# Moving W1 and p by 32 bytes in SBUF in a hypergraph convolution kernel

**Profiler page.** One profiled execution on the slowest core, in us unless ns is written; L12 is line 12 of the kernel. 1 busy time (PEld: TensorE's weight loads), 2 busy tenths in 40 slices (PEclk: granted clock), 3 DMA queues, 4 the chain that ended last, 5 costly groups with the idle time before them and its releaser, 6 DMA issues.

```text
span 353.9 us, 10522 instructions
## 1 busy us (share of the span) xinstructions
PE 334.7 (95%) x2844; PEld 330.1 (93%) x2844; DVE 330.8 (93%) x1082; ACT 247.5 (70%) x588; POOL 213.4 (60%) x268
## 2 busy tenths in 40 slices
PE   3789999999999999999999999999999999999982
PEld 2679999999999999999999999999999999999971
DVE  3899999999999999999999999999999999999984
ACT  4455677777777777777777777777777777777644
POOL 3756555567765555677555557765555677655420
PEclk9999999999999999999999999999999999999997
DMA  7532122433322323333232243322233333210002
GB/s 240 163 76 47 61 75 77 106 106 104 101 64 87 89 74 104 104 104 87 76 76 94 83 104 104 104 75 88 74 90 88 104 104 104 73 60 18 30 32 89
DMA packets 31582, 31.27 MB, mean 88 GB/s; under 512 B 17968, under 2 KB 18640, under 8 KB 31568
## 3 DMA queue, kind: packets, MB, share of 16 engines
q1 hardware_dynamic: 31568, 31.11, 30.9%
HBM read 18.78 MB, written 8.39 MB: 77 GB/s over the span
## 4 chain that ended last, share of the span: by engine, by line
PE 89%; DVE 6%; ACT 1%; issue 1%; DMA 1%; ACTq 0%; DVEq 0%
PE ys L438 16%; PE zr L412 16%; PE aps L394 8%; PE qs L455 8%; PE ys L443 8%; PE zr L417 8%; PE zr L426 7%; PE aps L377 4%; PE aps L379 4%; PE qs L460 4%; PE aps L399 4%; DMA adj_in<-in_adj_dram 1%; DVE r_lo L661 1%; DVE h L709 1%; DVE hb_lo L744 0%
## 5 line engine op out<-in xcount | busy, mean ns | idle before, releaser
L996 POOL TENSOR_TENSOR hb_hi<-ht,edge_inv 128x512 fp32r<-128x512 f32 x32 | 33.3, 1041 | 114.6 <-DVE edge_inv L731 114.6
L883 ACT ACTIVATE r<-v 128x512 f32<-128x512 f32 x64 | 40.5, 633 | 43.5 <-DVE v L579 43.5
L412 PE MATMUL zr<-w_hi,p_hi 128*128 128x256 f32 x256 | 64.5, 277 | 0.8 <-ACT p_hi L905 0.8
L412 PE MATMUL zr<-w_lo,p_hi 128*128 128x256 f32 x256 | 64.4, 276 | 0.0
L438 PE MATMUL ys<-w_hi,r_hi 128*128 128x256 f32 x256 | 61.8, 278 | 0.5 <-ACT r_hi L888 0.5
L438 PE MATMUL ys<-w_lo,r_hi 128*128 128x256 f32 x256 | 61.5, 277 | 0.0
L989 POOL TENSOR_TENSOR y_lo<-y,y_hi 128x256 fp32r<-128x256 f32 x64 | 46.6, 746 | 11.7 <-ACT y_hi L877 11.6
L417 PE MATMUL zr<-w_hi,p_lo 128*128 128x256 f32 x256 | 50.3, 278 | 0.0
L579 DVE SCALAR_TENSOR_TENSOR v<-zr,node_inv,b_all 128x512 f32<-128x512 f32 x64 | 47.4, 741 | 1.9 <-PE zr L417 1.4
L412 PEld LDWEIGHTS zr<-w_hi,p_hi 128*128 128x128 f32 x256 | 48.1, 188 | 0.9 <-issue 0.9
L438 PEld LDWEIGHTS ys<-w_hi,r_hi 128*128 128x128 f32 x256 | 48.1, 188 | 0.8 <-issue 0.8
(11 more groups left out here) (91 smaller groups left out, 991.1 us busy)
## 6 DMA issues: line engine op xcount, KB each, us to landing
adj_in<-in_adj_dram SPq DMA_DIRECT2D x32, 256.0 KB, 2.9
x_in<-in_x_dram SPq DMA_DIRECT2D x32, 256.0 KB, 2.7
out_dram<-out_sb SPq DMA_DIRECT2D x32, 256.0 KB, 2.0
w_in<-in_L_gnn_W_dram SPq DMA_DIRECT2D x2, 512.0 KB, 5.3
h_cols<-h SPq DMA_TRANSPOSE x30, 3.0
gamma_all<-in_L_gnn_gamma_dram SPq DMA_DIRECT2D x1, 256.0 KB, 5.9
b_all<-in_L_gnn_b_dram SPq DMA_DIRECT2D x1, 256.0 KB, 7.8
beta_all<-in_L_gnn_beta_dram SPq DMA_DIRECT2D x1, 256.0 KB, 8.1
```

Of the source, the lines that this page charges most:

```text
L412: pe.matmul(z_ps[t][:, cols], p_hi[:, k, at], w[:, k, cols], start=(k == 0 and w is w1_hi), stop=False)
L883: act.activation(r[:, t, :], v[:, t, :], ACT.Relu).then_inc(r_tile, 1)
```

**Old kernel.**

| what | value |
|---|---|
| measured time, median of 3 | 353.56 us (352.82 to 354.12) |
| profiled execution: time, span | 355.8 us, 353.9 us |
| TensorE matmuls busy | 334.7 us, 95%, 2844 instructions |
| TensorE weight loads busy | 330.1 us, 93% |
| VectorE busy | 330.8 us, 93% |
| ScalarE busy | 247.5 us, 70% |
| GpSimd busy | 213.4 us, 60% |
| granted TensorE clock | 0.994 of full speed |

**Task.**

```python
H  = (adj != 0)                       # incidence
w  = adj[:, 0, :]                     # edge weights: first row
Dn = 1 / (H @ w);  Be = 1 / H.sum(axis=nodes)
conv(x, W, b) = Dn * (H @ (Be * (H.T @ (x @ W.T)))) + b
h  = layer_norm(relu(conv(x, W1, b1)), gamma, beta)   # 256 -> 512
y  = conv(h, W2, b2) + x                              # 512 -> 256
out = layernorm(x + y)
```

**Change tried.** The declarations are put in another order; no other line differs. Counted from the declarations (sizes in bytes per partition, `eps` rounded up to 32), the starts are these, as remainders modulo 128:

| tensors | before | after |
|---|---|---|
| W1 (high, low) | 0 | 32 |
| p (high, low) | 64 | 96 |
| W2 (high, low) | 0 | 0 |
| r_hi, r_lo | 64 | 64 |
| hb, y | 32 | 32 |
| a, ht | 96 | 96 |
| x_hi, x_lo, r | 32 | 32 |

Within each stage of matmuls with 256 columns the weights start 64 bytes past the streamed operand, before and after. A seam is a place where the weights of a stage's first matmul do not start 64 bytes past what the stage ahead of it streamed. Leaving the transposes aside, two seams are 96 bytes modulo 128. Before, they lie between `hidden` and `aggregate_y` (0 to 96) and between `aggregate_x` and `project` (96 to 64). After, they lie between `aggregate_x` and `project` (96 to 64) and between `project` and `hidden` (0 to 96).

```diff
-        w1_hi = sb("w1_hi", [P, DT, DH], F32R)
-        w1_lo = sb("w1_lo", [P, DT, DH], F32R)
         w2_hi = sb("w2_hi", [P, HT_, DO], F32R)
         w2_lo = sb("w2_lo", [P, HT_, DO], F32R)
         fill32 = sb("fill32", [P, 8])
+        w1_hi = sb("w1_hi", [P, DT, DH], F32R)
+        w1_lo = sb("w1_lo", [P, DT, DH], F32R)
         hb_hi = sb("hb_hi", [P, ET, 2 * C], F32R)
         hb_lo = sb("hb_lo", [P, ET, C], F32R)
         y_hi = sb("y_hi", [P, CT, DO], F32R)
         y_lo = sb("y_lo", [P, CT, DO], F32R)
         fill64 = sb("fill64", [P, 8])
-        p_hi = sb("p_hi", [P, DT, C], F32R)
-        p_lo = sb("p_lo", [P, DT, C], F32R)
         r_hi = sb("r_hi", [P, HT_, C], F32R)
         r_lo = sb("r_lo", [P, HT_, C], F32R)
         fill96 = sb("fill96", [P, 8])
+        p_hi = sb("p_hi", [P, DT, C], F32R)
+        p_lo = sb("p_lo", [P, DT, C], F32R)
         a_hi = [sb(f"a_hi{j}", [P, CT, C], F32R) for j in range(2)]
```

**Effect.** New time over old: 1.0052, so slower.

The change makes the kernel slower: 355.96 us (median of 9 runs, 354.85 to 358.11) against 353.69 us (median of 9, 352.82 to 356.39). The ratio is 1.0052, with a 95% interval of 1.0027 to 1.0077, so about 1.8 us (0.0052 x 353.69). The profiled execution took 354.91 us, with a span of 353.1 us. That is shorter than the one profiled before (353.9 us) because single executions differ by more than the effect; the traces are therefore compared by the stages of their loops, not by their spans.

The account below looks back on a forecast made before the run. TensorE was taken to set the time, with 89% of the chain that ended last. 353.56 us plus 3.2 us for the slower first dense layer gave 356.8; the forecast was 356.7 us, range 351.4 to 358.0.

Parts of the forecast that it names:

- the layer's price: First dense layer: 24 matmuls slowed by 4.2 ns each, 0.10 us per image, 3.2 us over 32 images.
- the start itself sets the pace: First dense layer: operands starting 32 past a multiple of 64 run slow, so it loses 0.10 us per image.
- on the path in full: TensorE's loop: rows show no idle time, so the layer's whole 3.2 us over 32 images reaches the end.
- The way to the other side: y aggregation and build: pace is seam-started state; without seam both keep 113.3 ns, saving 3.0 us, 350.6 us; faster 0.22.
- The argument against it: y aggregation and build: their 20 slow matmuls never recovered in the rows, while the projection did; no size given.
- the 44 ns per image that were hoped for there: Build of A: the rival's saving of 8 x 5.5 ns, part of its 94 ns per image.

**Why the prediction was right about the time and wrong about the cause.**

**The outcome.** The forecast was 356.7 us, slower, by 0.10 us per image at the first dense layer. The kernel took 355.96 us, 1.0052 times the time before (1.0027 to 1.0077), and the layer went from 2.723 to 2.827 us per image in the traces. The direction and the layer's price were right. The price fitted because the layer went from the one to the other of two paces that the rows before already showed in other stages. That it was this layer that changed pace followed from a reason that does not hold, so this part was luck.

**The main cause, as the runs show it.** The 24 matmuls of the layer now run at the longer pace of TensorE's stream of weight loads and matmuls, about 118 ns from start to start where 113 ns was seen. Which of the two paces holds is not set by the layer's own addresses. It is a state that is handed on from stage to stage wherever the weights start 64 bytes past the stream ahead of them, and can change at a seam, where the distance is another (taken modulo 256 and signed). Before, the projection handed its shorter pace on to the layer (W2 at 0, p at 64), and the seam of +96 came only behind it, in front of the y aggregation. The change puts the seam of +96 in front of the layer (W2 at 0, p at 96): in all 28 images of the loop a projection of 2.72 to 2.74 us is followed by a layer of 2.82 to 2.83 us. The projection is fast in all of them, as it was before; the distance in front of it, -32, is the same in both kernels. With the seam of +96 gone from its front, the y aggregation inherits the longer pace from the layer, so it stays at 1.41 us; the build stays at 0.95 us. Nothing is won there in return for the 24 slow matmuls. With W2 and r moved so that the distance in front of the layer is 0, and W1 and p left where the change puts them, the layer took 2.74 us in each of the 14 images where the projection ahead was slow, and 2.83 us in the 15 where it was fast.

**The step that failed: "the start itself sets the pace".** The prediction put the slow pace down to operands that start 32 bytes past a multiple of 64. With every tensor moved on by 32 bytes, so that the layer starts at multiples of 64 again, the kernel took 355.82 us and the layer still 2.827 us. With W2 and r moved as well, and a distance of 64 in front of the layer, the same addresses of W1 and p gave 2.83 us in 18 images and 2.72 us in 10, always as the projection ahead. The starts were only in step with the seams in the trace before: in the loop each stage at a multiple of 64 lay behind a seam that leaves the shorter pace, or inherited it. The trace before also held the counterexamples. Early on, the layer at its old place, behind a slow projection, ran slow, and the y aggregation behind it, 32 past a multiple of 64, was fast after its first three matmuls:

```profile
30.25 0.28 PE L412 MATMUL zr<-w_hi,p_hi 128*128 128x256 f32 x1
...
33.08 0.28 PE L455 MATMUL qs<-y_hi,a_hi 128*128 128x256 f32 x1
...
34.46 0.28 PE L377 MATMUL aps<-hb_hi,ht 128*128 128x258 f32 x1
```

The layer took 2.83 us here and the aggregation 1.38. And the x aggregation, whose operands start 32 past a multiple of 64, ended at the shorter pace in 16 of 28 images of the loop and at the longer in 12.

**The way to the other side was half right.** It took the pace for a state that a seam starts, which is what was found. But it had the y aggregation and the build of A go fast once no seam lay in front of the aggregation. The aggregation inherits, and what it inherits from the layer is now slow. The argument against it, that these 20 matmuls never recovered in the rows shown, fits a state just as well: in the loop the slow aggregation stayed slow to its end. With a seam of 0 in front of the layer the y aggregation was fast, 1.36 us, behind each fast layer. The build was not: behind a fast aggregation it took 0.94 us, behind a slow one 0.95, so the 44 ns per image that were hoped for there did not exist.

**The second step that failed: "on the path in full".** The forecast took the whole 3.2 us for the end, because the rows of TensorE show no idle time in the middle. The layer's loss is 3.3 us (32 x 0.104), but an image grew by only 0.058 us, 1.9 us in all. There was a wait that the rows hide under the modelled end of the transposes of r: their row lasts 1.03 us, but the x aggregation starts 0.85 us after its beginning, and before the change it starts 0.21 us after VectorE ends the first half of `a_lo`, the low part of A, in all 25 images read. From the eighth transpose to the x aggregation it took 0.107 us on average before and 0.067 after, 1.3 us over 32 images, while the transposes themselves kept their 0.763 us. The x aggregation gave back another 0.009 us per image. So part of the loss went into a wait for VectorE. The term is read from the two traces; no run isolated it.

**What to carry to other kernels.**

Where weight loads and matmuls follow one another without a gap, read the pace of each stage from start to start, and compare stages of equal shape: a difference of 4 to 5 ns per matmul in one stage of 24 came to 3.3 us over 32 images here, nearly a per cent. Before a pace is put down to a tensor's own address, move everything by the same amount; if nothing changes, as here, it hangs on distances and on what ran ahead. A seam costs by what lies behind it: before the change the one that slows stood in front of the y aggregation, after it in front of the longer layer. None of the layouts tried was faster than the kernel before. And the busy share or a row without idle time does not prove that an engine never waits: where ends are modelled, compare the starts with the end of what the next stage reads.

**What the runs showed of the hardware.**

TensorE's stream at one granted clock (0.990 to 0.996 of full speed in the profiles compared here, the level of 2.4 GHz) has two lasting paces for the same 256-column matmul, 112 to 114 and 117 to 118 ns; with a distance of 96 inside the layer, when p alone was moved, there was a third, 120 ns. What a distance in front of a stage did, in images of the loop after the first 50 us:

| distance | seen at | effect |
|---|---|---|
| 64 | projection to layer and layer to y aggregation, W2 and r moved too | state handed on, 28 of 28 both times |
| +96 | projection to layer, the change | slow behind a fast stage, 28 of 28 |
| -32 | projection to layer, W2 at 96 and r at 160 with W1 and p as before the change | fast, 28 of 28, behind 17 fast and 11 slow |
| 0 | projection to layer, W2 at 96 and r at 160 with the change | turned, 29 of 29 |

The seam in front of the projection bears this out, by the pace at the end of each stage. At -32, in the kernel before, the projection was fast in 28 of 28 images, behind 16 fast and 12 slow x aggregations; at 0, with W2 and r moved too, it turned in 28 of 28; at 64, in both kernels with W2 at 96 and r at 160, it handed the state on in 28 of 28. All this holds for stages with a distance of 64 inside. With 32 inside, when W1 alone was moved, the layer was slow (2.83 us), yet the y aggregation behind it, at a distance of 64, was fast after three matmuls (1.38 us).

Behind -32 the first three matmuls are still slow where the stage ahead was fast (about 118 ns, then 113; all 17 images of the table's row and all 16 of the kernel before), and in some of the images where it was slow (8 of 11 and 5 of 12). +96 seems to turn the state as 0 does. It stood behind a slow stage of this kind only twice, both times before the loop had settled, and both times what followed was fast after three matmuls: the y aggregation at 33.08 us in the kernel before (1.38 us), and the layer at 27.71 us in the changed kernel with all tensors 32 bytes further on (2.74 us).

Both paces can be set beside a figure for a matmul by itself. By the Trainium skill, page "TensorE: Matmul & The Clock Gate", section "Back-to-back issue gap", the gap of a single isolated matmul at the full clock is the columns divided by 2.4 GHz plus 2.5 ns; an estimate from that figure for 256 columns is 109 ns. No stage here ran at it, with one weight load to each matmul (2844 of both): the shorter pace is about 4 ns above, the longer one about 9.

The layer with p alone moved took 2.88 us where 2.72 us was seen before, with the same instructions and, of the operands of these matmuls, only p at another remainder modulo 128. By the Trainium skill, page "SBUF — State Buffer", section "Who interferes with whom", TensorE reads the streamed operand and the weights through two independent ports. Two ports do not make the pace independent of where the two operands lie: how they lie to one another does set it in this kernel, by the measurement. Which part of the chip makes it so, no run here shows.
